# Reordered TensorE work in three places of an eight-layer attention and expert kernel

**Trace summary.** One profiled execution on the slowest core, in us unless ns is written; L12 is line 12 of the kernel. 1 busy time (PEld: TensorE's weight loads), 2 busy tenths in 40 slices (PEclk: granted clock), 3 DMA queues, 4 the chain that ended last, 5 costly groups with the idle time before them and its releaser, 6 DMA issues.

```text
span 332.4 us, 6278 instructions; the slowest of 8 cores (330.6 to 332.4 us)
## 1 busy us (share of the span) xinstructions
PE 314.2 (95%) x2322; PEld 189.2 (57%) x2322; DVE 207.8 (62%) x586; ACT 168.6 (51%) x348; POOL 83.0 (25%) x148
## 2 busy tenths in 40 slices
PE   8899999999999999999998999999899999999986
PEld 3354436447334448989954556556689933444464
DVE  4989944934687735554546688786322259796553
ACT  3467754451588854332455634442445336567352
POOL 5501130280210103000020866751480030000000
PEclk9999999999999999999999999999999999799999
DMA  7689998038960163000194000000700000000000
GB/s 174 136 171 233 291 284 287 5 72 190 237 247 2 35 117 74 0 3 0 24 340 144 2 0 2 0 2 5 227 1 2 1 0 2 0 2 3 0 0 16
DMA packets 10689, 27.67 MB, mean 83 GB/s; under 512 B 1627, under 2 KB 5284, under 8 KB 10276
## 3 DMA queue, kind: packets, MB, share of 16 engines
q1 hardware_dynamic: 10228, 26.44, 29.7%
q10 hardware_dynamic: 432, 0.85, 1.1%
HBM read 25.79 MB, written 1.44 MB: 82 GB/s over the span
## 4 chain that ended last, share of the span: by engine, by line
PE 71%; DVE 12%; issue 7%; ACT 3%; POOL 2%; POOLq 0%; DVEq 0%; ACTq 0%
PE ps L953 13%; PE ps L968 9%; PE ps L509 5%; PE ps L528 5%; PE ps L1369 4%; PE ps L495 3%; PE ps L481 3%; PE ps L1386 3%; PE ps L114 2%; DVE pbuf L1178 2%; DVE junk L722 2%; PE ps L1237 2%; PE ps L456 2%; PE ps L446 2%; PE ps L1364 1%
## 5 line engine op out<-in xcount | busy, mean ns | idle before, releaser
L953 PE MATMUL ps<-xn,weights_a 128*128 128x256 f32 x192 | 44.5, 381 | 0.9 <-ACT xn L227 0.5
L722 DVE CUSTOM_DVE_ANT_0 junk<-ps,masks 128x512 bf16<-128x512 f32 x64 | 41.2, 686 | 6.3 <-PE ps L481 5.7
L677 ACT ACTIVATE pbuf<-ps 128x512 f32<-128x512 f32 x64 | 35.9, 596 | 8.0 <-PE ps L509 7.6
L953 PEld LDWEIGHTS ps<-xn,weights_a 128*128 128x128 f32 x192 | 35.2, 190 | 5.4 <-ACT xn L227 0.7
L509 PE MATMUL ps<-qs,ks 98*128 98x256 bf16 (+1 forms) x192 | 30.7, 276 | 0.6 <-ACT qs L660 0.2
L1480 ACT ACTIVATE pbuf<-ps 128x512 f32<-128x512 f32 x32 | 17.4, 596 | 25.4 <-PE ps L1369 25.4
L528 PE MATMUL ps<-pbuf,vs 128*9 128x256 f32 x384 | 28.3, 386 | 0.6 <-ACT pbuf L677 0.3
L1526 DVE TENSOR_REDUCE mx<-ps 128x1 f32<-128x512 f32 x32 | 20.6, 684 | 12.9 <-PE ps L1337 12.8
L987 ACT ACTIVATE pbuf<-ps,cols 128x256 f32<-128x256 f32 x32 | 15.1, 474 | 24.9 <-PE ps L953 23.7
L677 ACT ACTIVATE pbuf<-sc 128x512 f32<-128x512 f32 x32 | 20.0, 630 | 10.9 <-DVE sc L732 10.9
L1027 DVE SCALAR_TENSOR_TENSOR xs<-ps,gate_we,xs 128x128 f32<-128x128 f32 x32 | 9.9, 347 | 24.2 <-PE ps L968 24.0
(11 more groups left out here) (255 smaller groups left out, 577.3 us busy)
## 6 DMA issues: line engine op xcount, KB each, us to landing
weights_a<-in_ffn_w SPq DMA_DIRECT2D x8, 512.0 KB, 11.0
weights_a<-in_ffn_w SPq DMA_DIRECT2D x2, 2048.0 KB, 11.7
ks<-k_slots SPq DMA_DIRECT2D x6, 384.0 KB, 7.9
wide<-in_wide_w SPq DMA_DIRECT2D x1, 2048.0 KB, 20.7
weights_b<-in_ffn_w SPq DMA_DIRECT2D x4, 512.0 KB, 23.4
weights_a<-in_ffn_w1a SPq DMA_DIRECT2D x4, 512.0 KB, 9.2
weights_a<-in_ffn_w1b SPq DMA_DIRECT2D x4, 512.0 KB, 11.2
k_slots<-kparts SPq DMA_DIRECT2D x9, 128.0 KB, 4.2
```

The costliest lines, as they stand in the source:

```text
L677: act.activation(c.pT[g % 2][:, n % GROUP, 2 * hf:2 * hf + 2, :], scores, ACT.Exp).then_inc(s["exped"].sem, 1)
L722: dve.tensor_tensor_reduce(c.junk[:, k, :], c.ps[2 * (u % 2) + k][:, :], other[q], 1.0, -3.4e38, ALU.add, ALU.max, c.mx[:, q, n:n + 1]).th ...
L953: ins = pe.matmul(c.ps[i % 4][:, g * S:g * S + S], w[:, e, f * P:f * P + P], c.xnT[:, :], start=True, stop=True)
```

**Timings so far.**

| quantity | value |
|---|---|
| time, median of 3 (lowest to highest) | 334.35 us (333.78 to 334.63) |
| profiled execution, its own time | 334.44 us |
| span of its slowest core | 332.4 us |
| TensorE matmul (PE) busy | 314.2 us, 95% |
| VectorE (DVE) busy | 207.8 us, 62% |
| ScalarE (ACT) busy | 168.6 us, 51% |
| GpSimd (POOL) busy | 83.0 us, 25% |
| chain that ended last, share on PE | 71% |
| chain that ended last, share on DVE | 12% |

**Reference program.**

```python
# first feed-forward: 8 experts, each takes its best 64 tokens of the 256
x = x + _L0_ffn_ref(_layernorm(x), L0_ffn_gate_w, L0_ffn_w1, L0_ffn_w2)
...
# second feed-forward: top 2 of 8 experts, gated with silu; two up-projections (W1a, W1b)
x = x + _L1_ffn_ref(_layernorm(x), L1_ffn_ln_w, L1_ffn_Wg, ..., L1_ffn_W1a, ..., L1_ffn_W1b, ..., L1_ffn_W2, ...)
# third attention: 16 heads of 64, 256 queries, 512 keys
        out = jnp.einsum('bhqk,bkhd->bqhd', attn, v).reshape(B, SQ, INNER)
        out = out @ w_out + b_out
        return out * jnp.tanh(gate[0])
# third feed-forward: top 2 of 8 experts, one up-projection with gelu
        def body(acc, params):
            W1e, b1e, W2e, b2e, we = params
            h = jax.nn.gelu(flat @ W1e + b1e, approximate=False)
            out = h @ W2e + b2e
            return (acc + out * we[:, None], None)
```

**Change tried.** In the first feed-forward the gate matmuls go ahead of K1, and two short filler matmuls (`keep_warm`) stand where K1 stood; K1 takes the place of K2, K2 goes behind the row matmuls, and the PSUM banks of the K pieces are changed to suit. The two `turn_back` groups (four transposes each) move behind the transposes of the next pair, with their copies on ScalarE. In the second and third feed-forwards the first up-projection is done by token blocks, with a wait for each block. In the third attention the output matmuls of two pairs are done together in every odd round.

```diff
 # Top2FFN.tensor (second and third feed-forward)
-        pe.wait_ge(*self.norm.s["xT_cp"].at(QC))
...
                     wait(pe, s["h_ready"], i - 3)
+                    if i == 0:
+
+                        for t in range(QC):
+                            pe.wait_ge(*self.norm.s["xT_cp"].at(t + 1))
+                            for g, w in enumerate(self.w1):
+                                at = g * S + t * P
+                                ins = pe.matmul(c.ps[0][:, at:at + P], w[:, 0, 0:P], c.xnT[:, t * P:t * P + P], start=True, stop=True)
+                        ins.then_inc(s["up"].sem, 1)
+                        continue
                     for g, w in enumerate(self.w1):
                         ins = pe.matmul(c.ps[i % 4][:, g * S:g * S + S], w[:, e, f * P:f * P + P], c.xnT[:, :], start=True, stop=True)
                     ins.then_inc(s["up"].sem, 1)
 # RoutedFFN.tensor_choose (first feed-forward)
         self.gate.tensor(pe)
-        kv.tensor(pe, (2,))
+        kv.tensor(pe, (1,))
...
         for bank, experts in ROW_BANKS:
-            if bank == 5:
-                pe.wait_ge(*kv.s["ev"].at(2))
...
-        kv.tensor(pe, (3, 4, 5))
+        kv.tensor(pe, (2, 3, 4, 5))
 # RoutedFFN.tensor
                 ins.then_inc(s["hT"].sem, 1)
+            if 1 <= p <= QC:
+                turn_back(p - 1)
             if 2 <= p < PAIRS + 2:
...
                 ins.then_inc(s["down"].sem, 1)
-            if p < QC:
-                turn_back(p)
 # RoutedFFN.scalar
-            if p < QC:
-                act.wait_ge(*s["back_tr"].at(p + 1))
-                act.activation(self.back[:, :, p * P:p * P + P], c.ps[p][:, :].rearrange("p (e t) -> p e t", e=PAIRS), ACT.Copy
+            if 1 <= p <= QC:
+                q = p - 1
+                act.wait_ge(*s["back_tr"].at(p))
+                act.activation(self.back[:, :, q * P:q * P + P], c.ps[q][:, :].rearrange("p (e t) -> p e t", e=PAIRS), ACT.Copy
                                ).then_inc(s["back_cp"].sem, 1)
 # WideKV
-        self.k_banks = [core.ps[i] for i in (1, 5, 2, 3, 2, 3, 2, 5)]
+        self.k_banks = [core.ps[i] for i in (1, 2, 3, 2, 3, 2, 3, 5)]
...
-            if p in (4, 5, 6):
+            if 3 <= p <= 6:
                 pe.wait_ge(*s["ev"].at(p - 1))
 # WideAttention.tensor
-            if b >= 2:
+            if b % 2 and b >= 3:
+                self.out(pe, b - 3)
                 self.out(pe, b - 2)
 # TensorE stream
                 n1.tensor(pe)
-                kv2.tensor(pe, (1,))
+                keep_warm(c, pe, c.ps[0], 2)
                 f0.tensor_choose(pe, kv2)
 # ScalarE stream
-                kv2.scalar(act, (0, 1))
+                kv2.scalar(act, (0,))
                 f0.gate.exponentials(act)
-                kv2.scalar(act, (2, 3, 4, 5))
+                kv2.scalar(act, (1, 2, 3, 4, 5))
```

**Predicted.** TensorE was taken to bound the kernel at all changed places, leaving only exposed time between matmuls to win. About 0.6 us (first feed-forward), 0.5 us (second and third) and 0.5 us (third attention) made 1.6 us: 332.8 us, range 331.9 to 333.9.

**After the run.** Change in run time: -0.33%.

| | before | after |
|---|---|---|
| time, median of 9 (lowest to highest) | 334.58 us (333.78 to 335.05) | 333.29 us (332.50 to 334.18) |
| ratio after to before, 95% interval | | 0.9967 (0.9953 to 0.9980) |
| span of the eight cores in the profiled execution, median | 331.1 us | 329.55 us |

What follows compares the result with a forecast made beforehand.

Steps and rivals of the forecast that it cites:

- The gate: First feed-forward: gate waits behind two fillers (0.43 us) instead of K1 (0.86 us); the whole 0.43 us reaches the first up-projection.
- The other half of the step: First feed-forward: K2, now behind the row matmuls, fits into VectorE's token ranking before the first up-projection; no size given.
- The turn-backs: First feed-forward: both groups now stand behind transposes (0.44 against 0.59 us), winning 0.15 us, perhaps as much again at the second up-projection.
- The token blocks: Second and third feed-forward: first up-projection waits for the first copy alone, starting 0.31 and about 0.25 us earlier; sum about 0.5 us.
- The joined output matmuls: Third attention: three output groups join others, saving 0.2 us each, 0.6 us; counted as 0.5 us.
- VectorE takes a little back in the even rounds: Third attention: VectorE, nearly as full in a round, may eat part of the shorter even rounds; 0.6 us counted as 0.5 us.
- The exposed 0.2 us at a change of shape: Third attention: output group takes 0.64 us against 0.44 us for four instructions; 0.2 us is shape change and exposed weight load.
- The strongest way to the other side: Third attention: TensorE outruns VectorE, doubled groups add to odd rounds; K2 delays gather 0.86 us: about 335.4 us; chance of slower 0.05.
- The most likely outcome of the forecast: Whole kernel: faster by over 0.3%, chance 0.72; within 0.3% had 0.23 and slower 0.05.

**Why the prediction was right, and where its terms were off.**

**The main cause.** The kernel took 333.29 us instead of 334.58 us, ratio 0.9967 (0.9953 to 0.9980). TensorE is busy for 95% of the span, and at these places the chain of waits, the work that ended last, runs over it, but for the first feed-forward's token ranking and two stretches of the third attention, where it ran over VectorE. The change takes short pieces out of that chain in five places, and each gain is kept to the end. Over the eight cores the stages sum to 1.4 us: 0.40 us from the gate of the first feed-forward, which no longer stands behind K1 (a piece of the third attention's key projection), 0.30 us from the turn-back transposes (the four-matmul groups that `turn_back` issues), 0.35 us from the joined output matmuls of the third attention, 0.15 and 0.20 us from the earlier first up-projections of the second and third feed-forward. With the first feed-forward's parts alone exactly its two stages were shorter, by 0.4 and 0.3 us, and no other moved; with the joined output matmuls alone the third attention went from 54.60 to 54.30 us and no other stage moved.

**The gate, forecast 0.43 us.** The step was: fillers of 0.43 us in place of K1's 0.86 us, everything behind follows. Measured 0.40 us: the time from the first key piece K0 to the row matmuls went from 4.10 to 3.70 us, and with four fillers, which take 0.86 us as K1 did, it was back at 4.10 us. The other half of the step was that the displaced piece, now K2 behind the row matmuls, fits into VectorE's token ranking. It did, and only just. From the rows to the first up-projection it took 10.80 us in every kernel. K2 pushed the first of the two gather matmuls back by 0.87 us, from 6.34 to 7.21 us behind the rows. The second one had waited 0.63 us for the ranking and then taken 1.13 us in the chain; now it waits for nothing and takes 0.90 us. These 0.63 and 0.23 us are K2's 0.86 us. VectorE's last result comes about 0.1 us ahead of its use, so the stretch that VectorE bounded is now bounded by TensorE: another piece of work in it would cost its full length. That it fitted is in part luck, as the prediction had worked out no size for this hole.

**The turn-backs, forecast 0.15 us "and perhaps as much again".** Measured 0.30 us, both halves, so that the whole layer gave 0.7 us for the 0.6 us forecast. One transposing group costs 0.44 us behind other transposes and 0.59 us behind an up-projection; and the second up-projection, now directly behind the first, joins it in 1.87 us instead of two groups of 1.01 us. Each of the two is worth 0.15 us.

**The token blocks, forecast 0.31 and 0.25 us, measured 0.15 and 0.20 us.** The step was: the first up-projection waits for ScalarE's copy of the first token block alone and starts half the length of both copies earlier. The mechanism was right and the size of this term wrong, for two reasons. First, I took half of the length of the two copies (0.63 and 0.54 us). They overlap on ScalarE: one alone takes 0.38 or 0.29 us, so that only 0.25 us could be had in either layer. Second, TensorE started 0.14 us behind the copy and no longer 0.04 us. With both blocks waited for but the matmuls still cut, the stages were 43.95 and 36.95 us, longer than before the change (43.85 and 36.90 us); with the two waits ahead of the first matmul in the old order, the step was 0.04 us again and the second feed-forward's stage 43.60 us. So the cutting is free, and the order in which two waits are written costs 0.10 us.

**The joined output matmuls, forecast 0.5 us, measured 0.35 us.** The step was: three output groups join others and save 0.2 us each, and VectorE takes a little back in the even rounds, which lose their group. A joined group takes 1.09 us against twice 0.64 us, so 0.19 us each, 0.57 us for three, as I had worked out. I had given VectorE 0.1 us of that; the even rounds, which are shorter by a whole output group, took back 0.24 us. The output group had stood in TensorE's stream where it covered other engines' work. Without it TensorE waits in round 2 for VectorE's maxima (1.21 us behind the normalisation, which this round no longer needs at once), in round 4 for ScalarE's row copy (0.39 us instead of 0.32 us for the same matmuls), and in round 6 for two exponentials and the row copy. In the chain, the last leading scores of round 1 end at 190.20 us and the output groups of rounds 3, 5 and 7 at 201.38, 213.60 and 225.12 us before, and at 188.80, 199.84, 211.93 and 223.39 us after, so the three pairs of rounds gain 0.14, 0.13 and 0.06 us. Against 0.19 us each, VectorE took 0.05 us back in the first pair, and the pairs whose even round waits for ScalarE lost 0.06 and 0.13 us. With the row copy put between the two exponentials the stage took 54.30 us: the order of ScalarE's work does not matter, its sum does. I had named this loss, but charged it to VectorE alone, where most of it is ScalarE's, and too low.

The exposed 0.2 us at a change of shape is the common part of the turn-backs and the output groups. The Trainium skill, page "TensorE: Matmul & The Clock Gate", section "The mechanism", says that TensorE pulls a weight load ahead of running matmuls when it targets rows that do not conflict or the background weight buffer. The trace agrees inside a group, where a load of 0.19 us hides and a matmul of 128 columns comes every 0.11 us; what exactly holds the first load at a change of shape no run here shows.

**The strongest way to the other side, 335.4 us, did not come.** It needed K2 to push the whole gather back by 0.86 us, and only the first half of the gather moved, as told above. It also needed the doubled groups to come on top in the odd rounds; but over two rounds the number of output matmuls is the same as before, and the joined group was shorter than its two parts. Even the pair of rounds that gained least gained 0.06 us.

**The total.** Forecast 1.6 us, measured 1.1 to 1.3 us by the times and 1.4 us by the stages. That the sum came close is in part luck: the first feed-forward gave 0.1 us more than forecast, the token blocks and the output matmuls 0.15 us less each. The most likely outcome of the forecast, faster by over 0.3%, came with 0.33%, and the interval (0.20 to 0.47%) does not tell it from a gain just below 0.3%.

**What to carry to other kernels.**

When TensorE bounds a stage, look for matmul groups that stand alone between groups of another shape: here each cost 0.15 to 0.2 us beyond its columns, and joining two took exactly one such price away. A piece of work that nothing waits for belongs where TensorE stands idle: K2 cost nothing in a hole of 0.86 us (0.63 us of waiting and 0.23 us of a slower start behind it), while work ahead of the gate costs its full length: two more fillers of 0.43 us cost 0.4 us. But a group that is moved away also uncovers what it covered, so count for the round that gets shorter what ScalarE and VectorE must finish before TensorE's next step. Where two waits stand ahead of one matmul, try both orders: here with the one that ends late written first, TensorE started 0.10 us earlier. And measure changes of 0.1 us by distances between instructions over all cores, not by the times of whole executions.

**What the runs showed of the hardware that I had not expected.**

The order of two waits ahead of a matmul is worth 0.10 us: with the wait that ends late written last, TensorE started 0.14 us behind ScalarE's copy, with it written first 0.04 us, and nothing else was changed.

In six of the eight profiles one core, or in one case two, needed 64.2 us instead of 62.9 to 63.0 us for the part behind the third feed-forward, whatever the kernel. It is the granted clock in the fourth attention. The windows of the kernel before, first its core 4, then its core 5 (columns: stretch, its length, busy us and instructions of the five engines, granted clock, DMA share, GB/s):

```profile
280.00:284.00 4.00, 2.69 (x24) 1.32 (x23) 4.00 (x13) 2.58 (x5) 0.40 (x2) 1.00 0.00 0
284.00:288.00 4.00, 3.85 (x40) 1.56 (x39) 3.61 (x11) 2.77 (x6) 0.40 (x2) 1.00 0.00 0
...
280.00:284.00 4.00, 2.90 (x22) 1.19 (x21) 4.00 (x12) 2.56 (x5) 0.37 (x2) 0.88 0.00 0
284.00:288.00 4.00, 4.00 (x28) 1.71 (x26) 2.44 (x7) 2.04 (x4) 0.40 (x2) 0.69 0.00 0
```

Both cores run the same program and TensorE idles for over a microsecond in the first stretch, but only on core 5 does the clock leave its upper level of 2.4 GHz for the lower one of 1.2 GHz for part of the time, a mean of 0.88 and then 0.69; its last part took 64.2 us where core 4's took 63.0 us. Why one core loses the clock and the other does not, no run here shows. Since the metric is the slowest core, this, with the cores' different starts (K0 at 51.5 to 52.7 us in the changed kernel), is as large as the whole gain.
